# A routed feed-forward with three batches sorted by expert and one dense, in place of two and two

### What does this kernel compute?

```python
x = x + tanh(g_xattn[0]) * xattn(layernorm(x), ctx, ...)   # (4, 256, 128); aft, layer norm, relu feed-forward, layer norm
xf = layernorm(x)
scores = einsum('btd,ed->bte', xf, gate_w)                 # 8 experts
topk_scores, topk_idx = top_k(scores, 2)
total_probs = sum(one_hot(topk_idx, 8) * softmax(topk_scores)[..., None], axis=-2)
h12 = einsum('btd,ehd->bteh', xf, w12)                     # w12 (8, 512, 128)
hidden = silu(h12[..., :256]) * h12[..., 256:]
expert_out = einsum('bteh,edh->bted', hidden, w3)          # w3 (8, 128, 256)
out = x + tanh(g_ffn[0]) * sum(total_probs[..., None] * expert_out, axis=-2)
```

### Which lines change?

Batches 0, 1 and 2 are routed, and only batch 3 is dense. The sorted rows now take up to 19 blocks (`NB`), so there are 19 gathers of rows, and 12 gathers of outputs in place of 8. The picks and ranks are made batch by batch (`pick_top2`, `rank_rows`), as each batch's scores come, and joined in `place_blocks`; ScalarE makes the rows of the inverting matmul (`rows_marked`). The first chunk of gathered rows has one block, the others two. The dense units are 8, each a whole expert with both column halves for 256 tokens, and all their steps stand behind the last block; the probabilities of batch 3 are spread during the blocks. The rest of the front's order is changed too; only the steps named here are shown.

```diff
-HALVES = 2
-HALF = N // HALVES
-HT = TILES // HALVES
-UNITS = E * ECH
-DENSE = TPB
-SPLIT = 11
-NB = (2 * HT * P + E * (P - 1)) // P
+ROUTED = 3
+RT = TPB * ROUTED
+RN = RT * P
+GROUPS = (slice(0, RT), slice(RT, TILES))
+EARLY = 2
+NB = (2 * RT * P + E * (P - 1)) // P
 CHUNK = 2
-CHUNKS = -(-NB // CHUNK)
+CHUNKS = 1 + -(-(NB - 1) // CHUNK)
...
+    "attention": (53, 60, 68, 95),
+    "feed forward 0": (73, 79, 89, 121),
+    "feed forward 1": (77, 84, 92, 133),
+    "feed forward 2": (86, 90, 100, 137),
+    "xf transposed": (103, 111, 128, 196),
+    "scores": (105, 117, 134, 209),
+    "top 2": (109, 118, 132, 207),
+    "rank": (113, 130, 136),
+    "route": (141, 222),
+    "probs transposed": (230,),
...
-WEIGHTS_AT = {"band": 4, "exp": 10, "ew": 11, "gate low": 34, "order": 67, "rank": 144, "inverse": 152, "owners": 167}
-IN_AT = [112, 120, 126, 127, 142, 143, 147, 148, 155, 156, 166, 247, 255, 257, 276, 277]
-OUT_AT = [131, 136, 146, 150, 161, 162, 163, 246, 249, 253, 259, 260, 266, 267, 280, 281]
-GATHER_AT = [133, 149, 151, 153, 198, 199, 202, 205, 206, 220, 221, 229, 250, 251, 258]
-CHUNK_AT = [165, 170, 175, 186, 197, 207, 222, 227]
-BLOCK_IN_AT = [172, 173, 179, 181, 183, 189, 194, 200, 208, 212, 217, 224, 228, 232, 236]
-BLOCK_OUT_AT = [180, 188, 191, 195, 204, 211, 214, 219, 226, 231, 235, 240, 242, 244, 245]
-Y_GATHER_AT = [261, 264, 265, 268, 269, 270, 279, 282]
-ROWS_AT = [271, 278]
+WEIGHTS_AT = {"band": 5, "exp": 10, "ew": 29, "order": 72, "gate low": 82, "place": 138, "inverse": 139, "owners": 140}
+IN_AT = [250, 251, 260, 262, 269, 275, 276, 285]
+OUT_AT = [259, 264, 273, 274, 278, 286, 287, 288]
+GATHER_AT = [115, 116, 119, 120, 122, 123, 124, 125, 126, 127, 131, 135, 147, 155, 156, 181, 183, 184, 192]
+CHUNK_AT = [144, 148, 152, 161, 167, 179, 190, 203, 219, 231]
+BLOCK_IN_AT = [145, 151, 153, 158, 164, 170, 171, 175, 180, 193, 194, 202, 213, 217, 221, 227, 234, 240, 243]
+BLOCK_OUT_AT = [154, 162, 166, 172, 177, 187, 197, 205, 210, 215, 220, 223, 228, 232, 236, 242, 246, 248, 249]
+Y_GATHER_AT = [206, 238, 239, 254, 255, 263, 265, 270, 271, 289, 290, 291]
+ROWS_AT = [277, 292]
...
+UNIT_BANKS = ((5, 6, 7), (0, 1, 2))
+BLOCK_BANK, BLOCK_T_BANK, BLOCK_Y_BANK, CHUNK_BANK = [0, 1], 2, 3, 4
+RANK_BANK, INVERSE_BANK = 1, 0
...
+        def unit_banks(u):
+            return UNIT_BANKS[0 if u < EARLY else (u - EARLY + 1) % 2]
+        def same_banks(u):
+            return u - 1 if u < EARLY else u - 2
 
         def chunk(c):
-            return range(CHUNK * c, min(CHUNK * c + CHUNK, NB))
+            return range(CHUNK * c - 1, CHUNK * c + 1) if c else range(1)
+        def chunk_of(j):
+            return (j + 1) // CHUNK
...
             def store_xf(b):
 
-                sp.wait_ge(xf_done, TPB * (b + 1))
-                sp.dma_start(xf_dram.rearrange("(t p) d -> p t d", p=P)[:, tok(b - DENSE), :], xf[:, b, :, :]).then_inc(xf_out, 16)
+                for i in range(TPB):
+                    first, apart = ROW_AT[TPB * b + i]
+                    sp.wait_ge(xf_done, TPB * b + i + 1)
+                    sp.dma_start(xf_dram[first:first + apart * P, :].rearrange("(p a) d -> p a d", a=apart),
+                                 xf[:, b, i, :].unsqueeze(1).broadcast_to([P, apart, D])).then_inc(xf_out, 16)
...
-                    sp.wait_ge(rows_done, HT)
-                    sp.dma_start(out[:, HALF:N], x[:, HT:TILES, :].rearrange("p t d -> p (t d)")).then_inc(out_done, 16)
+                    for b in range(ROUTED):
+                        sp.wait_ge(rows_done, TPB * (b + 1))
+                        sp.dma_start(out[:, T * b:T * b + T], x[:, tok(b), :].rearrange("p t d -> p (t d)")) \
+                          .then_inc(out_done, 16)
 
             sp.wait_ge(acc_done, E)
-            sp.dma_start(out[:, 0:T], acc[:, 0:T]).then_inc(out_done, 16)
-            sp.wait_ge(acc_done, E + 1)
-            sp.dma_start(out[:, T:HALF], acc[:, T:HALF]).then_inc(out_done, 16)
-            sp.wait_ge(out_done, 16 * 3)
+            sp.dma_start(out[:, RN:N], acc[:, :]).then_inc(out_done, 16)
+            sp.wait_ge(out_done, 16 * B)
...
+            def pick_top2(b):
+                mine = tok(b)
+                dve.wait_ge(sc_ready, b + 1)
...
+                if b < ROUTED:
+                    dve.wait_ge(is_done, b + 1)
+                    dve.tensor_tensor(either[:, mine, :], chosen[:, 0, mine, :], chosen[:, 1, mine, :],
                                       ALU.add).then_inc(either_done, 1)
...
+            def rank_rows(b):
+                mine = tok(b)
+                local = bank[RANK_BANK][:, 3 * E * b:3 * E * (b + 1)].rearrange("p (s e) -> p s e", e=E)
+                dve.wait_ge(rank_ready, b + 1)
+                if b == 0:
+                    dve.tensor_copy(rk[:, b, :, :], local).then_inc(rk_done, 1)
+                else:
+                    dve.tensor_tensor(rk[:, b, :, :], local, rk[:, b - 1, 2:3, :].broadcast_to([P, 3, E]),
+                                      ALU.add).then_inc(rk_done, 1)
+                dve.wait_ge(rk_done, b + 1)
+                dve.tensor_tensor(picked[:, :, mine, :], chosen[:, :, mine, :],
+                                  rk[:, b, 0:TPB, :].unsqueeze(1).broadcast_to([P, 2, TPB, E]), ALU.mult).then_inc(sel_step, 1)
+                dve.wait_ge(sel_step, 3 * b + 1)
...
+                dve.wait_ge(within_done, b + 1)
+                if b == 0:
+                    dve.wait_ge(ld_grid, 16)
+                else:
+                    dve.wait_ge(atrow_done, TPB * b)
+                dve.tensor_tensor(at_slot[:, :, :, :],
+                                  grid[:, G_SLOT:G_SLOT + P].unsqueeze(1).unsqueeze(1).broadcast_to([P, 2, TPB, P]),
+                                  within[:, :, mine].unsqueeze(3).broadcast_to([P, 2, TPB, P]),
+                                  ALU.is_equal).then_inc(slot_done, 1)
+            def place_blocks():
+                dve.wait_ge(rk_done, ROUTED)
+                dve.tensor_tensor(above[:, :, :], rk[:, ROUTED - 1, 2, :].unsqueeze(2).broadcast_to([P, E, RT]),
+                                  grid[:, G_STEP:G_STEP + RT].unsqueeze(1).broadcast_to([P, E, RT]),
                                   ALU.is_gt).then_inc(place_step, 1)
                 dve.wait_ge(place_step, 1)
                 dve.tensor_reduce(need[:, :], above[:, :, :], AX.X, ALU.add).then_inc(place_step, 1)
                 dve.wait_ge(place_step, 2)
-                dve.tensor_tensor_scan(upto[:, :], need[:, :], zeros[:, 0:E], 0.0, ALU.add, ALU.add).then_inc(upto_done, 1)
-                dve.wait_ge(upto_done, 1)
-                dve.tensor_tensor(base[:, :], upto[:, :], need[:, :], ALU.subtract).then_inc(place_step, 1)
+                dve.tensor_tensor_scan(upto[:, 1:E + 1], need[:, :], zeros[:, 0:E], 0.0, ALU.add, ALU.add).then_inc(upto_done, 1)
+                dve.wait_ge(upto_done, 2)
+                dve.wait_ge(sel_step, 3 * ROUTED)
+                dve.tensor_tensor(picked[:, :, :, :], chosen[:, :, 0:RT, :],
+                                  upto[:, 0:E].unsqueeze(1).unsqueeze(1).broadcast_to([P, 2, RT, E]),
+                                  ALU.mult).then_inc(place_step, 1)
                 dve.wait_ge(place_step, 3)
-                dve.scalar_tensor_tensor(out=place[:, :, :], in0=base[:, :].unsqueeze(1).broadcast_to([P, HT, E]),
-                                         scalar=float(P), in1=ranks, op0=ALU.mult, op1=ALU.add).then_inc(place_step, 1)
+                dve.tensor_reduce(based[:, :, :], picked[:, :, :, :], AX.X, ALU.add).then_inc(place_step, 1)
                 dve.wait_ge(place_step, 4)
-                dve.tensor_tensor(picked[:, :, :, :], chosen[:, 1, :, :, :],
-                                  place[:, :, :].unsqueeze(1).broadcast_to([P, 2, HT, E]), ALU.mult).then_inc(place_step, 1)
+                dve.scalar_tensor_tensor(out=slot0[:, :, :], in0=based[:, :, :], scalar=float(P), in1=start[:, :, :],
+                                         op0=ALU.mult, op1=ALU.add).then_inc(place_step, 1)
                 dve.wait_ge(place_step, 5)
+                dve.tensor_tensor(in_block[:, :, :],
+                                  slot0[:, :, :].rearrange("p k t -> p (k t)").unsqueeze(2).broadcast_to([P, 2 * RT, NB]),
+                                  grid[:, G_BLOCK:G_BLOCK + NB].unsqueeze(1).broadcast_to([P, 2 * RT, NB]),
+                                  ALU.is_equal).then_inc(inblock_done, 1)
+                dve.wait_ge(within_done, ROUTED)
                 with nc.allow_low_precision(reason="whole numbers below 4096"):
-                    dve.tensor_reduce(pos_id[:, :, :], picked[:, :, :, :], AX.X, ALU.add).then_inc(pos_done, 1)
-                dve.wait_ge(pos_done, 1)
-                dve.tensor_scalar(start[:, :, :], pos_id[:, :, :], 0xFFFF - (P - 1), None, ALU.bitwise_and).then_inc(slot_step, 1)
-                dve.wait_ge(slot_step, 1)
```

(162 more changed lines are left out.)

325 lines of the change are left out of this document (119 added, 206 removed).

### Where does the old version spend its time?

How to read it: one execution, slowest core, us unless ns; L and a number is a source line. 1 busy time by engine, 2 the same in 40 slices (tenths; PEclk the granted TensorE clock), 3 DMA queues, 4 the chain that set the end, 5 groups by cost and what they waited for, 6 DMA issues and landing times.

```text
span 121.5 us, 2088 instructions
## 1 busy us (share of the span) xinstructions
PE 110.3 (91%) x608; PEld 87.1 (72%) x608; DVE 82.9 (68%) x285; ACT 61.9 (51%) x154; POOL 49.9 (41%) x64
## 2 busy tenths in 40 slices
PE   5939999997999999999999999689999997999970
PEld 5929678994899779897777564468888874674740
DVE  0399998987977854998698986843444320629992
ACT  0234679967956689617441115446768663130300
POOL 1277343999723431330000077777620000477600
PEclk9999999999999999999999999999999999999999
DMA  3889994000000000002019922113696111021104
GB/s 98 252 240 278 353 425 181 5 0 3 0 0 5 0 0 0 0 0 77 12 34 272 321 96 57 54 43 77 89 59 98 39 53 51 22 63 45 43 24 173
DMA packets 8075, 11.06 MB, mean 91 GB/s; under 512 B 1416, under 2 KB 5512, under 8 KB 8064
## 3 DMA queue, kind: packets, MB, share of 16 engines
q1 hardware_dynamic: 6320, 8.60, 21.9%
q0 software_dynamic: 736, 1.51, 8.4%
q10 hardware_dynamic: 1008, 0.82, 2.2%
HBM read 9.14 MB, written 1.79 MB: 90 GB/s over the span
## 4 chain that ended last, share of the span: by engine, by line
PE 38%; issue 25%; DVE 14%; POOL 13%; DMA 6%; POOLq 1%; ACT 1%; SPq 1%; DVEq 0%
POOL hr L426 9%; PE bank L1056 6%; PE bank L1070 6%; PE bank L1024 4%; DMA x<-x_in 3%; POOL yg L433 3%; PE bank L981 3%; PE bank L983 3%; PE bank L982 3%; PE bank L992 2%; DMA yg<-y_dram,pos_id 2%; DVE emb L515 2%; PE bank L1068 2%; PE bank L1038 1%; PE bank L1036 1%
## 5 line engine op out<-in xcount | busy, mean ns | idle before, releaser
L426 POOL DMA_INDIRECT hr<-xf_dram,row_id x15 | 14.5, 967 | 19.6 <-DVE row_id L676 15.4
L405 POOL TENSOR_TENSOR rstd<-ve,mhalf 128x2 f32<-128x2 f32 x16 | 11.2, 698 | 21.3 <-DVE ve L495 20.8
L919 ACT ACTIVATE hid<-bank 128x512 f32<-128x512 f32 (+1 forms) x17 | 9.6, 571 | 19.9 <-PE bank L983 13.6
L1220 PE MATMUL bank<-hid,ex 128*128 128x512 f32 (+1 forms) x36 | 15.4, 549 | 0.3 <-DVE hid L717 0.3
L433 POOL DMA_INDIRECT yg<-y_dram,pos_id x8 | 7.9, 993 | 18.0 <-DMA y_dram<-ys 15.8
L717 DVE TENSOR_TENSOR hid<-hid,bank 128x512 f32<-128x512 f32 (+1 forms) x17 | 10.9, 653 | 5.5 <-PE bank L983 3.7
L981 PE MATMUL bank<-xfT_hi,ex_hi 128*128 128x512 f32 x32 | 14.4, 449 | 0.0
L699 DVE TENSOR_TENSOR bhid<-bhid,bank 128x256 f32<-128x256 f32 x15 | 6.3, 420 | 9.2 <-ACT bhid L898 9.0
L983 PE MATMUL bank<-xfT_hi,ex_lo 128*128 128x512 f32 x32 | 12.6, 393 | 0.0
L982 PE MATMUL bank<-xfT_lo,ex_hi 128*128 128x512 f32 x32 | 12.5, 390 | 0.0
L411 POOL TENSOR_TENSOR ex_lo<-ex,ex_hi 128x512 fp32r<-128x512 f32 x8 | 10.0, 1279 | 5.4 <-ACT ex_hi L816 5.4
(11 more groups left out here) (146 smaller groups left out, 250.8 us busy)
## 6 DMA issues: line engine op xcount, KB each, us to landing
ex<-experts_in SPq DMA_DIRECT2D x4, 768.0 KB, 8.9
pall<-p_dram SPq DMA_DIRECT2D x8, 256.0 KB, 5.2
x<-x_in SPq DMA_DIRECT2D x4, 128.0 KB, 3.0
cx<-ctx_in SPq DMA_DIRECT2D x4, 128.0 KB, 3.1
w<-w_in SPq DMA_DIRECT2D x2, 256.0 KB, 4.8
y_dram<-kv SPq DMA_DIRECT2D x8, 64.0 KB
y_dram<-ys SPq DMA_DIRECT2D x7, 64.0 KB
wa<-wa_in ACTq DMA_DIRECT2D x1, 256.0 KB, 4.3
```

Source lines behind the costliest of these rows:

```text
L405: pool.tensor_tensor(rstd[:, norm, tok(b)], ve[:, norm, tok(b)], mhalf[:, :], ALU.pow).then_inc(rstd_done[norm], 1)
L426: pool.indirect_dma_start(gathered(j), None, xf_dram[:, :], bass.IndirectOffsetOnAxis(row_id[:, j:j + 1], 0)).then_inc(ld_chunk[j // CHUNK ...
L1220: mm = pe.matmul(y_bank(v, i)[:, tokens], ex[:, v, cut], hid[:, u % HID_SLOTS, tokens], start=(c == 0), stop=(c == ECH - 1))
```

### How long did it take before?

| | |
|---|---|
| time before, median of 3 runs | 124.22 us (124.09 to 124.59) |
| the profiled execution's own time | 123.24 us |
| its span | 121.5 us |
| TensorE matmuls | 110.3 us (91%) |
| VectorE | 82.9 us (68%) |
| ScalarE | 61.9 us (51%) |
| GpSimd | 49.9 us (41%) |

### What happened to the run time?

Change in run time: +4.3%.

The changed kernel takes 130.58 us (median of 10 runs, 129.09 to 133.73) against 124.67 us for the kernel before beside it; the ratio is 1.0429, with a 95% interval of 1.0369 to 1.0488. It is slower. Each kernel shows a faster and a slower state from one execution to another, and the ratios and intervals here are of fast executions alone, so they are not the quotients of the medians. The profiled execution's own time is 130.51 us, its span 128.6 us, 7.1 us longer than the span before. The front ends up to 3 us earlier or later from one trace to another (the transpose of batch 0's `xf` came between 44.39 and 47.39 us in the changed kernel and its variants), so between traces distances are compared rather than times.

The account below looks back on a forecast made before the run. Routed rows and dense units were to end together: row ids at 60, y gathers from about 101, the last at 115.3, plus about 6, near 121 against a span of 121.5; predicted 123.4 us, between 119.5 and 127.0.

Parts of the forecast that it names:

- the earlier start: Ahead of the blocks: row ids 9 us earlier, at 60, and 2 us more from the smaller first chunk.
- The dense work that is saved: Dense units on TensorE: eight fewer, at 2.2 us each, save some 18 us, most of which go into waiting.
- four blocks at 1.45 us: Between row ids and y gathers: four more blocks at the pace of 1.45 us add 5.8 us.
- four y gathers at 1.30 us: Behind the blocks: twelve y gathers instead of eight, 1.30 us apart, cost 5.2 us more.
- the start of the gathers: End of routing: about 4 us sooner by waiting for batch 2, some 5 us by shorter steps; row ids at 60.
- strongest way to the other side: Routing: early picks and ranks hold up VectorE, row ids at 63 or 64, about 127 us; slower overall had 0.36.
- The way from the row ids to the y gathers: Row ids at 60 to y gathers at about 101, instead of 104.8 for the y gathers before.
- Batch 3's transposes and scores: Dense batch 3's work on the way to the y gathers: some 1.5 us added.
- The tail: After the last y gather at about 115.3: landing, six adds and the store add about 6, ending near 121.
- both ways end together: Dense units, 18 us behind blocks ending near 98.5, plus a tail of about 5, end with the rows near 121.

### Why was the prediction wrong?

The forecast was 123.4 us, slightly faster; measured were 130.58 us, slower by 4.3%.

**The main cause.** The rows of a routed batch take one long way, from the row ids over the gathers, the blocks, the store and the y gathers to the last add, and what the third routed batch adds to it costs more than the earlier start gives back. In the changed kernel the blocks take 31.93 us from the first start to the last instead of 20.28, 11.6 us more: about 5.8 for four more blocks, 3.1 for a slow start of the first ones and 2.8 for work of the dense batch 3 between them. Against this the first block starts only 8.3 us earlier (68.54 against 76.88), and from the first y gather to the end it takes 4.7 us more (21.40 against 16.73). That such pieces are not hidden was shown on the kernel before: four more blocks alone raised its time to 133.23 us (8.6%), and four more y gathers alone to 129.15 us (5.2%). The dense work that is saved, about 18 us of TensorE (eight units of 2.24 us), could give back only what of it had held up the routing: most of it had filled the wait for routing and gathers, where TensorE was busy for 25.9 of 26.8 us, and is now busy for 13.2 of 22.5.

Behind the blocks the changed kernel has a second way of nearly the same length. All eight dense units stand there, and the chain of waits that ended last goes through them (first product at 104.39, last sum at 124.00) to the last adds. With 8 y gathers instead of 12, in a variant with matmuls of zeros added in TensorE's waits, the kernel took 130.52 us instead of 131.10, and in the traces only about 0.2 us was won from the first y gather to the end. So the last 4.7 us can't be put down to the y gathers alone. What the kernel would take with dense units put back ahead of the blocks, into the wait for routing, was not tried.

**The prices were right, the earlier start wasn't.** The forecast did count four blocks at 1.45 us (measured 1.45, apart from the five distances named below) and four y gathers at 1.30 us (measured 1.27: 13.98 us over 11), and said that most of the saved TensorE time would go into waiting. That step held. The step that failed first is the start of the gathers: the row ids, from which the gathers take their rows, were put at 60 us and came at 63.39, so 5.7 us earlier than before instead of 9. The forecast had named this as its strongest way to the other side (the early batches' picks and ranks hold up VectorE, row ids at 63 or 64, about 127 us), but had not put it into the sum. The way had been sized by dropping the dense units from it and by halving the tiles to pick. What took their place is in the chain of waits of the changed kernel, in the lines between the last feed-forward of batch 2 and its scores:

```profile
47.03 0.52 DVE ab L583 x2
47.73 0.24 DVE top L612 x2
47.97 0.35 DVE topi L615 x3
...
49.02 0.54 DVE x L594 x2
...
51.45 0.70 DVE at_slot L679
52.18 0.91 ACT at_row L929 x2
53.09 0.78 ACT xf L866 x2
53.91 0.69 PE bank L1129 x2
54.68 1.91 PE bank L1105 x4
56.60 0.67 PE bank L1147 x4
```

VectorE picks batch 0's experts (`top`, `topi`) before it makes batch 2's `x`, and ranks them (`at_slot`), and ScalarE marks their rows (`at_row`), before batch 2's `xf` may follow. That held batch 2 up by about 2.8 us, an estimate from these rows and GpSimd's: 1.2 from 47.74, when GpSimd had the inverse root that `x` needs, to 48.94, when VectorE began it; and 1.6 from 51.4, when `xf` could have begun (the next inverse root was there at 51.26, and its shift takes 0.17), to 53.0. So routing batch by batch put the early batches' picks onto the last batch's way. This is read from the chain; moving them was not tried. Ahead of the scores stands also a product of batch 3's feed-forward, 1.91 us at half clock; the scores' input was there at 55.01, and they began at 56.39. With matmuls of zeros in TensorE's waits the clock stayed up and the row ids came 1.1 us sooner.

**The way from the row ids to the y gathers was 2.8 us longer than forecast.** It took 43.81 us (63.39 to 107.20) instead of 41. Batch 3's transposes and scores had been put at 1.5 us within the blocks. Two places alone show nearly twice that: the starts from 87.63 to 90.66, with its scores between them, and from 95.26 to 97.90, with the transposes of its probabilities, are 5.67 us instead of 2.9, so 2.8 us for this work. And the first three distances were 7.46 us instead of 4.35, which the forecast had not counted at all. The blocks spread so over 4.4 us more than forecast; 1.5 us of it was made up ahead of the first block and behind the last.

**The half clock was left out, but it is a small part.** After TensorE had waited between 46 and 49 us (busy for 1.13 us of 3.00) the granted clock was 0.50, the 1.2 GHz level, from 49 to 62 us, and again low, 0.54, from 65 to 75 us, after a wait of 3.83 us for the first gathered rows. That looks like the whole answer to the slow first blocks, and it was the first theory. It isn't: with matmuls of zeros in TensorE's waits, which kept the clock at 1.00, the first three distances were 5.71 us, but now the gathers (one each 1.25 us) held the first blocks back by 0.83 and 0.75 us, the starts spread over 31.45 us instead of 31.93, and the time was 129.83 us with a ratio of 1.0355 (1.0261 to 1.0449), which overlaps that of the changed kernel (1.0369 to 1.0488). About 1.4 us in the trace up to the last block, and 0.9 us to the end, is what the clock is worth. The Trainium skill (TensorE: Matmul & The Clock Gate, Part 1) names the same two levels, 1.2 and 2.4 GHz, and an idle engine as what leads to the lower one; the rows here agree.

**The tail was 1.7 us longer than forecast.** From the last y gather to the end 5.7 us had been put, 7.4 were measured. The last six adds of rows stand behind the sums of the dense units on VectorE (124.34, right after the last sum at 124.00), and the stores come after them. That both ways end together, as the forecast had it, is true, but both ended late: the blocks were put to end near 98.5 us, and the first dense product came at 104.39; from there to the end it took 24.2 us instead of 23.

In sum the end was forecast near 121 us of the span and came at 128.6: 3.4 from the row ids, 2.8 from there to the y gathers, 1.7 from the tail, and 0.3 less for the pace of the y gathers. How the row ids would come with the picks in another order, and the end with the dense units in another place, stays open.

### What carries over to other kernels?

Work that only fills a wait gives nothing back when it is taken out, while work that is added to the way that everything waits for is paid; so price a move from a parallel kind of work to a serial one by the serial pieces that it adds, and the saving by what bounds the end, not by engine time. When a routing step is cut into batches, ask where the first batches' pieces stand in the queues of the engines on the last batch's way. And a clock that has fallen in a wait is not yet a cause: ask what the engine would wait for next at full clock. Where two ways end together, shortening one of them gains next to nothing (about 0.2 us for four y gathers less).

### What did the runs show of the hardware?

An indirect gather of 128 rows of 512 bytes kept GpSimd for 0.95 us and came every 1.25 us, and the gathers of block rows landed a median of 3.0 us after their issue (the y gathers, of the same size, 2.5); once the clock was up, TensorE waited 0.83 and 0.75 us for them at the first blocks. The Trainium skill (DMA: Bandwidth & Descriptors, Anatomy of one DMA, the GpSimd path) fits 2.0 us plus the bytes over 436,000 per us for one DMA on this path, by which 64 KB would take 2.15 us, an estimate; the measured 3.0 and 2.5 us decide here.

Where TensorE reads the 19 owners of the blocks into its registers, its next matmul started 2.1 us after VectorE had written them, in four traces with matmuls of zeros behind that step (61.19 to 63.32, 62.03 to 64.15, 62.62 to 64.75, 63.85 to 65.98). What stands behind that step is late: 34 passes of zeros, put there to fill a wait, ran for 6.39 us, most of it at half clock, and the first block came 4.4 us later behind the row ids (9.60 us instead of 5.15).
